# A folded gate/value/decay product in 12 deep matmuls instead of 18 shallow ones

## The chip, the cores and the metric

The kernel runs on one core of a Trainium2 chip. The metric is the device time of one execution in microseconds (us). The engines that matter are TensorE (PE; its weight loads are listed apart as PEld), VectorE (DVE), ScalarE (ACT), GpSimd (POOL) and SyncE (SP), which issues the DMAs. Each engine works through its own list of instructions in order; semaphores make one wait for another.

## The reference, cut to what matters

The program turns 4 x 1024 token numbers into embeddings (three sine layers, a linear map `wo`, `bo`), runs a gated recurrence and a gated feed-forward layer on them, and then a second feed-forward layer. The part that the change touches is the projection of the normalised embedding onto gate, value and decay:

```python
out = (einsum(sines, wo) + bo) * impulse_scale * active      # sines: 64 per token
h = layernorm(out)
xn = h * rsqrt(mean(h * h) + 1e-6) * rms_mix_w
g = einsum('bsd,ed->bse', xn, Wg) + bg
v = einsum('bsd,ed->bse', xn, Wv) + bv
d = einsum('bsd,ed->bse', xn, Wd) + bd
x_scan = sigmoid(g) * tanh(v);  a = 0.001 + 0.998 * sigmoid(d)
# h_t = a_t * h_(t-1) + x_scan_t, along the sequence
```

Since `out` is linear in the 64 sines and a constant, the three projections are computed as one product of a folded weight (65 x 768) with 65 rows per token: 64 scaled sines and one scale row. Each factor is split into a part `hi`, rounded to the matmul's type, and the remainder `lo`; the product is the sum of hi x hi, lo x hi and hi x lo.

## The kernel before, in words

The 4096 tokens go in 8 chunks of 512. Iteration i of the main body works on three chunks at once: the recurrence of chunk i, the gated layer of chunk i-1, and the second feed-forward layer of chunk i-1 and i-2. Iterations 0 and 1 are written out, 2 to 7 are a loop of two per turn, 8 and 9 drain the pipeline. The order on each engine is fixed by its code; there is no scheduler.

The folded weight is made once, in iteration 0: TensorE multiplies the centred embedding matrix with the loaded weights into two PSUM banks (`fold_weights`, line 467), ScalarE copies each half rounded into `wc_hi` (`folded_hi`, 658), and DVE subtracts to get `wc_lo` (`folded_lo`, 867).

In each chunk, TensorE spreads the tokens' scales over the rows of a PSUM bank (`spread_scales`, 475), DVE multiplies them with the sines into `xs` (`scaled_sines`, 944), ScalarE copies `xs` rounded into `xs_hi` (764), and DVE subtracts to get `xs_lo` (`scaled_sines_lo`, 949). TensorE then computes six tiles of 128 x 512 (`folded_product`, 482), three matmuls each, and ScalarE takes each through a tanh (770). The tiles rotate through four PSUM banks, `mmb`; before a bank is written again TensorE waits for the engine that empties it (`bank_free`). The matmul of `folded_product` is 65 rows deep:

```python
terms = [(wc[a][:, cols], xsp[b][:]) for a, b in ((0, 0), (1, 0), (0, 1))]
for n, (lhs, rhs) in enumerate(terms):
    mm = pe.matmul(dst, lhs, rhs, start=n == 0, stop=n == len(terms) - 1)
```

Around it in iteration i: on TensorE the last three output products of the gated layer stand ahead (`swiglu_out`, 511), and behind it two quarters of the down projection of chunk i-2 (`down`, 522), the transposes of the normalised chunk i-1 (`to_columns`, 488, which waits for `xn3_rdy`), a third quarter, and the transposes of the recurrence's result (622). On DVE, behind `scaled_sines_lo` come the last piece of the interpolation for chunk i-2 (`values`, 897 and 900), the residual sum of chunk i-1 (986, which waits for the last `swiglu_out`), its statistics (921, 926), the product of gate and value (1002, which waits for line 770), the first half of the recurrence (1011), and `third_norm` (955), which writes the `xn` that line 488 transposes. GpSimd turns the decay's tanh into a factor (358) and takes the root of the variances that `third_norm` uses (399). `split_lo` (859) and `whole_lo` (874) prepare other weights on DVE in iteration 0.

Of the kernel before, what the change touches and what calls it, by code (L numbers as in the profile page):

```python
# [20 lines left out]
F32 = mybir.dt.float32  # L21
# [6 lines left out]
P = 128  # L28
# [25 lines left out]
def tower(nc, ids, ids_rows, w_sine, w_emb, impulse, vectors, w_gvd, w_gu, w_out, f_w1, f_w2, f_b2,  # L54
# [12 lines left out]
    with ExitStack() as ctx:  # L67
# [20 lines left out]
        x3 = place["x3"].rearrange("p (b n) -> p b n", b=2)  # L88
        xs = place["xn"][0:HB, 0:CH]
        embc = x3[0:HB, 1, 0:D]  # L90
        embt = x3[:, 1, D:D + KD * (HB + 1)].rearrange("p (k n) -> p k n", k=KD)
        h3 = place["h3"].rearrange("p (b t d) -> p b t d", b=2, d=D)
# [35 lines left out]
        wgu, wout = pair("wgu", KD, 2 * FS * P), [sb("wout", [P, FS, D])]  # L128
        wc = [sb(f"wc_{s}", [HB, 3 * D], F32R) for s in ("hi", "lo")]
        xsp = [sb(f"xs_{s}", [HB, CH], F32R) for s in ("hi", "lo")]  # L130
        emb_st = sb("emb_st", [HB, 6])
        emb_mv = sb("emb_mv", [HB, 2])
        wf1, wf2 = pair("wf1", KD, FF * P), pair("wf2", FF, D)
# [71 lines left out]
        x3_rdy, h_rdy, xs_hi, gvd_th, sq_rdy, t3_hi = (stage(n, k) for n, k in (  # L205
            ("x3_rdy", 1), ("h_rdy", 1), ("xs_hi", 1), ("gvd_th", NG), ("sq_rdy", 1),
            ("t3_hi", KD)))
# [94 lines left out]
        def _(sp):  # L302
# [30 lines left out]

        NIDS, NTOKLOAD, NSMALL = 16 * 2, 16 * 2, 16 * 3


        @block.gpsimd
        def _(pool):
# [9 lines left out]
            pool.wait_ge(s_const, 7)  # L348
            nc.gpsimd.memset(x3[HID:HID + 1, 0], 1.0).then_inc(s_const, 1)
            pool.wait_ge(s_fold, 2)  # L350
            nc.gpsimd.memset(x3[HID:HID + 1, 1], 1.0).then_inc(s_const, 1)
            pool.wait_ge(s_const, 9)

# [68 lines left out]
        def _(pe):  # L422
# [29 lines left out]
            def fold_transpose():  # L452

                pe.wait_ge(s_center, 3)
                for k in range(KD):
                    mm = pe.transpose(trb[0][:, k * P:k * P + HB], embc[:, k * P:(k + 1) * P], ident[0:HB, 0:HB])
                mm.then_inc(s_emb_t, 1)

            def fold_weights():

                pe.wait_ge(s_emb_s, 1)
                pe.wait_ge(loads["gvd"], 16)
                pe.wait_ge(s_tok_t, 2 * NPAIR + 2)
                src = st_gvd.rearrange("p (k n) -> p k n", k=KD)
                for half in range(2):
                    for k in range(KD):
                        mm = pe.matmul(mmb[half][0:HB, 0:GW], embt[:, k, 0:HB], src[:, k, half * GW:(half + 1) * GW],  # L467
                                       start=k == 0, stop=k == KD - 1)
                    mm.then_inc(s_fold, 1)
# [72 lines left out]
            def body(i, first, pair_):  # L542
                if active(first, 0):
                    if first == 0:
                        pe.wait_ge(loads["small"], NSMALL)
                        pe.wait_ge(s_const, 8)
                        fold_transpose()
                    wait(pe, h3_rdy, i - 1, 2, behind=1)
                    if first == 1:
                        pe.wait_ge(s_const, 9)  # L550
                    embed(i, first)
                    if first == 0:
                        fold_weights()
# [88 lines left out]
        def _(act):  # L642
# [75 lines left out]
            def body(i, first, pair_):  # L718
# [86 lines left out]
        def _(dve):  # L805
# [19 lines left out]
            for n in range(3 * NPAIR):  # L825
# [7 lines left out]
                if n == NPAIR:  # L833
# [9 lines left out]

                    V.bn_stats(emb_st[:], wemb[0:HB, :]).then_inc(s_center, 1)
# [3 lines left out]
                    V.tensor_scalar(embc[:], wemb[0:HB, :], emb_mv[:, 0:1], None, ALU.subtract).then_inc(s_center, 1)  # L848
            dve.wait_ge(s_emb_t, 1)
            for k in range(KD):  # L850
                ins = V.tensor_scalar(embt[:, k, 0:HB], trb[0][:, k * P:k * P + HB], norm_w[:, 0, k:k + 1], None, ALU.mult)
            ins.then_inc(s_emb_s, 1)
# [76 lines left out]
            def body(i, first, pair_):  # L929
# [170 lines left out]
```

## Time and profile before

| | us |
|---|---|
| median of 3 runs | 518.72 |
| the runs | 517.27, 518.72, 518.93 |
| the profiled execution | 517.49 |
| its span, first to last instruction | 515.7 |
| mean granted TensorE clock in it, as a share of 2.4 GHz | 0.962 |

A row of the page's first part gives an engine's busy time, its share of the span and its number of instructions. A timeline row gives start, length, engine, line, operation, the tile written and the tile read, how many instructions are merged, and in brackets the idle time of the engine ahead and what ended it. Matmuls are pipelined, so the distance of two starts, not the length, is what one costs. The chain of waits lists start, length, engine and line of the work that the end of the program hangs on. A table by stretches lists length, then busy time and instructions of each engine, the granted clock of TensorE (1.00 is 2.4 GHz, 0.50 is 1.2 GHz), and the share and rate of DMA.

### The profile page before, as it was taken

Reading aid. Unit: us, or ns where it says so; the run is one execution under the profiler, and the core shown is the slowest. Engines: PE = TensorE matmul, PEld = TensorE weight load, DVE = VectorE, ACT = ScalarE, POOL = GpSimd, SP = SyncE. Lnnn points to the kernel's source line nnn. Section 1 sums busy time; section 2 is a strip of 40 time slices with the busy share of each in tenths; the row PEclk is TensorE's granted clock in tenths of the full one; section 3 lists DMA queues with packets and bytes.
Section 4 is the critical chain, followed back from the end, with each engine's and each line's share of the span. In section 5 each row is a group of like instructions: output and inputs, shape, how many; then the busy total and the mean of one; then the engine's idle time right before and its main releaser. Section 6 shows DMA issues by size and latency. Waiting matters only on the chain.

```text
span 515.7 us, 6982 instructions
## 1 busy us (share of the span) xinstructions
PE 482.7 (94%) x2356; PEld 396.1 (77%) x2356; DVE 397.2 (77%) x647; ACT 278.3 (54%) x436; POOL 120.9 (23%) x150
## 2 busy tenths in 40 slices
PE   7867999889999999999999999999999999999954
PEld 4325678568898888888897889888988888789844
DVE  5845664668996899689977998789968996896595
ACT  4876412498147933685348714891478335930580
POOL 1041630221522062205121332205220621000000
PEclk8875999999999999999999999999999999999996
DMA  8600000000001000100001000100010001000101
GB/s 250 210 1 1 0 0 1 0 2 1 0 2 42 0 2 0 42 1 0 0 0 41 0 0 0 41 0 0 0 41 0 0 0 37 4 1 2 41 0 41
DMA packets 7855, 10.34 MB, mean 20 GB/s; under 512 B 733, under 2 KB 6942, under 8 KB 7838
## 3 DMA queue, kind: packets, MB, share of 16 engines
q1 hardware_dynamic: 7838, 10.12, 6.0%
q8 instruction: 9, 0.15, 0.1%
q14 instruction: 8, 0.07, 0.0%
HBM read 5.93 MB, written 4.19 MB: 20 GB/s over the span
## 4 chain that ended last, share of the span: by engine, by line
PE 77%; DVE 13%; ACT 6%; issue 1%; DMA 1%; POOL 0%; POOLq 0%; SPq 0%; DVEq 0%; ACTq 0%
PE bank L495 37%; PE bank L511 16%; PE bank L522 9%; PE bank L482 6%; PE bank L488 3%; PE bank L622 2%; PE bank L447 2%; DVE wf_lo L874 1%; DVE arena L891 1%; DVE arena L897 1%; DVE arena L888 1%; DVE arena L916 1%; DVE bank L910 1%; DVE arena L831 1%; PE bank L467 1%
## 5 line engine op out<-in xcount | busy, mean ns | idle before, releaser
L511 PE MATMUL bank<-wout,sw 128*128 128x256 f32 x384 | 88.1, 379 | 0.0
L495 PE MATMUL bank<-xt_a_hi,wgu_hi 128*128 128x512 f32 x192 | 81.3, 423 | 4.2 <-DVE xt_a_lo L880 1.8
L511 PEld LDWEIGHTS bank<-wout,sw 128*128 128x128 f32 x384 | 72.2, 190 | 10.3
L495 PE MATMUL bank<-xt_a_hi,wgu_lo 128*128 128x512 f32 x192 | 75.6, 394 | 0.0
L495 PE MATMUL bank<-xt_a_lo,wgu_hi 128*128 128x512 f32 x192 | 75.5, 393 | 0.0
L743 ACT ACTIVATE arena<-bank 128x512 f32<-128x512 f32 x48 | 28.4, 593 | 79.3 <-PE bank L495 78.9
L888 DVE TENSOR_TENSOR arena<-arena 128x1024 f32<-128x1024 f32 x32 | 44.0, 1374 | 22.3 <-ACT arena L686 22.3
L785 ACT ACTIVATE arena<-bank,vecs 128x512 int16<-128x512 f32 x64 | 42.6, 679 | 33.0 <-PE bank L495 33.0
L522 PE MATMUL bank<-wf_hi,ffn 128*128 128x256 f32 x224 | 54.5, 283 | 0.0
L522 PE MATMUL bank<-wf_lo,ffn 128*128 128x256 f32 x224 | 53.6, 279 | 0.0
L495 PE MATMUL bank<-xt_b_hi,wf_hi 128*128 128x512 f32 x128 | 52.5, 410 | 0.7
L495 PE MATMUL bank<-xt_b_hi,wf_lo 128*128 128x512 f32 x128 | 50.6, 395 | 0.0
L495 PE MATMUL bank<-xt_b_lo,wf_hi 128*128 128x512 f32 x128 | 50.6, 395 | 0.0
L770 ACT ACTIVATE arena<-bank,vecs 128x512 f32<-128x512 f32 x48 | 32.7, 688 | 26.3 <-PE bank L482 26.3
L495 PEld LDWEIGHTS bank<-xt_a_hi,wgu_hi 128*128 128x128 f32 x192 | 36.5, 190 | 13.0 <-issue 3.9
L495 PEld LDWEIGHTS bank<-xt_a_lo,wgu_hi 128*128 128x128 f32 x192 | 36.5, 190 | 7.9
L522 PEld LDWEIGHTS bank<-wf_lo,ffn 128*128 128x128 f32 x224 | 42.1, 188 | 0.5
L522 PEld LDWEIGHTS bank<-wf_hi,ffn 128*128 128x128 f32 x224 | 42.0, 188 | 0.5
L495 PEld LDWEIGHTS bank<-xt_a_hi,wgu_lo 128*128 128x128 f32 x192 | 36.4, 190 | 7.2
L965 DVE SCALAR_TENSOR_TENSOR arena<-arena,bank 128x512 f32<-128x512 f32 x48 | 32.5, 676 | 11.9 <-ACT arena L743 11.9
L891 DVE TENSOR_TENSOR arena<-arena 128x1024 f32<-128x1024 f32 x32 | 39.3, 1229 | 1.1
L897 DVE SCALAR_TENSOR_TENSOR arena<-arena 128x1024 f32<-128x1024 f32 x32 | 39.0, 1220 | 0.4
(118 smaller groups left out, 905.9 us busy)
## 6 DMA issues: line engine op xcount, KB each, us to landing
out<-arena SPq DMA_DIRECT2D x7, 512.0 KB, 2.9
arena<-f_w SPq DMA_DIRECT2D x2, 1024.0 KB, 13.0
arena<-w_gu SPq DMA_DIRECT2D x1, 1536.0 KB, 8.4
arena<-w_gvd SPq DMA_DIRECT2D x1, 768.0 KB, 5.0
arena<-w_out SPq DMA_DIRECT2D x1, 768.0 KB, 10.1
out<-arena SPq DMA_DIRECT2D x2, 256.0 KB, 2.1
arena<-ids SPq DMA_DIRECT2D x2, 128.0 KB, 3.6
arena<-w_sine SPq DMA_DIRECT2D x1, 192.0 KB, 3.8
```

The costliest lines, as they stand in the source:

```text
L482: mm = pe.matmul(dst, lhs, rhs, start=n == 0, stop=n == len(terms) - 1)
L488: mm = pe.transpose(trb[k][:, t * P:(t + 1) * P], src[:, t, k * P:(k + 1) * P], ident[:])
L495: mm = pe.matmul(dst, lhs, rhs, start=n == 0, stop=n == len(terms) - 1)
L511: mm = pe.matmul(dst, sw[:, a, rows_], wout[0][:, f, :], start=f == 0 and t % 2 == 0, stop=f == FS - 1 and t % 2 == 1, skip_group_check=True)
L522: mm = pe.matmul(mmb[use % 4][:, t % 2 * D:(t % 2 + 1) * D], ffn[:, b, t * P:(t + 1) * P], wf2[e][:, b, :], start=b == 0 and e == 0, stop= ...
L743: nc.scalar.activation(th[:, f % 2], mmb[(GU0 + 2 * f) % 4][:], ACT.Tanh, scale=0.5).then_inc(th_rdy[0], 1)
L770: nc.scalar.activation(gvd[:, g, k], mmb[(GVD0 + n) % 4][:], ACT.Tanh, bias=gvd_b[:, g, k:k + 1], scale=1.0 if g == 1 else 0.5).then_inc(g ...
L785: nc.scalar.activation(num[:, b], src, ACT.Identity, bias=f1_b[:, b:b + 1]).then_inc(num_rdy[0], 1)
L888: V.tensor_tensor(g[:, 1], g[:, 1], g[:, 0], ALU.subtract).then_inc(diff_rdy[0], 1)
L891: V.tensor_tensor(g[:, 1], g[:, 1], num2[:, q], ALU.mult).then_inc(prod_rdy[0], 1)
L897: V.scalar_tensor_tensor(out=g[:, 0], in0=g[:, 1], scalar=1.0 / SEG, in1=g[:, 0], op0=ALU.mult, op1=ALU.add).then_inc(interp_rdy[0], 1)
L965: V.scalar_tensor_tensor(out=th[:, f % 2], in0=th[:, f % 2], scalar=1.0, in1=gate, op0=ALU.add, op1=ALU.mult).then_inc(sg_rdy[0], 1)
```

## The change

Two row blocks are stacked so that one matmul does the work of more than one. The tiles `wc_hi`, `wc_lo`, `xs_hi`, `xs_lo` of 65 rows become `wc_main`, `wc_rest`, `xs_main`, `xs_rest` of 128 rows. `xs_main` holds the rounded sines in rows 0 to 63 and their remainders in rows 64 to 127, against `wc_main` with the rounded weights twice. `xs_rest` holds the rounded sines again in its first 64 rows, against the weights' remainders, and scale rows in rows 64 to 127, whose weights in `wc_rest` hold the bias as rounded part and remainder; rows 96 and up of `xs_rest` are replaced by remainders. All six tiles then take two matmuls of 128 rows, 12 instead of 18.

To fill the tiles, ScalarE makes two copies per chunk instead of one, DVE two subtractions instead of one, and DVE's `scaled_sines` works on 128 rows. In iteration 0, ScalarE's `folded_hi` has three copies per half instead of one, and DVE's `folded_lo` three pieces per half instead of one. The fold's transposes, scalings and products are 128 wide instead of 65. SyncE issues two more loads of one row, behind a wait for a fill, and GpSimd fills 64 rows instead of one.

```diff
+        wc_main, wc_rest = (sb(f"wc_{s}", [P, 3 * D], F32R) for s in ("main", "rest"))
+        xs_main, xs_rest = (sb(f"xs_{s}", [P, CH], F32R) for s in ("main", "rest"))
...
-            sp.dma_start(wemb[0:HID + 1, :], w_emb).then_inc(loads["small"], 16)
+            sp.wait_ge(s_const, 8)
+            sp.dma_start(wemb[0:HB, :], w_emb).then_inc(loads["small"], 16)
+            sp.dma_start(wemb[HB:HB + 1, :], w_emb[HID:HB, :]).then_inc(loads["small"], 16)
+            sp.dma_start(wemb[96:97, :], w_emb[HID:HB, :]).then_inc(loads["small"], 16)
...
-            nc.gpsimd.memset(x3[HID:HID + 1, 0], 1.0).then_inc(s_const, 1)
+            nc.gpsimd.memset(wemb[HID:, :], 0.0).then_inc(s_const, 1)
+            pool.wait_ge(s_const, 8)
+            nc.gpsimd.memset(x3[HID:, 0], 1.0).then_inc(s_const, 1)
...
             def folded_product(dst, cols):
-                terms = [(wc[a][:, cols], xsp[b][:]) for a, b in ((0, 0), (1, 0), (0, 1))]
-                for n, (lhs, rhs) in enumerate(terms):
-                    mm = pe.matmul(dst, lhs, rhs, start=n == 0, stop=n == len(terms) - 1)
-                return mm
+                pe.matmul(dst, wc_main[:, cols], xs_main[:], start=True, stop=False)
+                return pe.matmul(dst, wc_rest[:, cols], xs_rest[:], start=False, stop=True)
...
-                    wait(pe, xs_hi, i, 1)
+                    wait(pe, xs_hi, i, 2)
...
             def folded_hi():
-                    ins = nc.scalar.activation(wc[0][:, half * GW:(half + 1) * GW], mmb[half][0:HB, 0:GW], ACT.Copy)
+                    cols = slice(half * GW, (half + 1) * GW)
+                    for part in range(2):
+                        nc.scalar.activation(wc_main[part * HID:(part + 1) * HID, cols], mmb[half][0:HID, 0:GW], ACT.Copy)
+                    ins = nc.scalar.activation(wc_rest[HID:, cols], mmb[half][HID:, 0:GW], ACT.Copy)
...
-                    nc.scalar.activation(xsp[0][:], xs, ACT.Copy).then_inc(xs_hi[0], 1)
+                    nc.scalar.activation(xs_rest[:], xs, ACT.Copy).then_inc(xs_hi[0], 1)
+                    nc.scalar.activation(xs_main[0:HID], xs[0:HID], ACT.Copy).then_inc(xs_hi[0], 1)
...
             def folded_lo():
-                    V.tensor_tensor(wc[1][:, cols], mmb[half][0:HB, 0:GW], wc[0][:, cols].bitcast(F32),
-                                    ALU.subtract).then_inc(s_wlo_v, 1)
+                    V.tensor_tensor(wc_rest[HID:HB + 1, cols], mmb[half][HID:HB + 1, 0:GW],
+                                    wc_rest[HID:HB + 1, cols].bitcast(F32), ALU.subtract).then_inc(s_wbias, 1)
+                    V.tensor_tensor(wc_rest[0:HID, cols], mmb[half][0:HID, 0:GW], wc_main[0:HID, cols].bitcast(F32),
+                                    ALU.subtract)
+                    dve.wait_ge(s_wbias, half + 1)
+                    V.tensor_copy(wc_rest[HID:HB, cols], mmb[half][HID:HB, 0:GW]).then_inc(s_wlo_v, 1)
...
-                    V.tensor_tensor(xs, trb[0][0:HB, :], x3[0:HB, parity], ALU.mult).then_inc(xs_rdy[0], 1)
+                    V.tensor_tensor(xs, trb[0][:], x3[:, parity], ALU.mult).then_inc(xs_rdy[0], 1)
...
-                    V.tensor_tensor(xsp[1][:], xs, xsp[0][:].bitcast(F32), ALU.subtract).then_inc(xs_lo[0], 1)
+                    V.tensor_tensor(xs_main[HID:], xs[0:HID], xs_rest[0:HID].bitcast(F32), ALU.subtract)
+                    V.tensor_tensor(xs_rest[96:], xs[96:], xs_rest[96:].bitcast(F32), ALU.subtract).then_inc(xs_lo[0], 1)
```

On DVE, in an iteration of the loop, the place between the last product of the gated layer (`sw`) and the statistics (`BN_STATS`) reads before as follows; `ISA` and `REGISTER_ALU` rows belong to the waits of the loop:

```order
L970 TENSOR_TENSOR sw<-arena,bank 128x512
L240 ISA
L944 TENSOR_TENSOR arena<-bank,arena 65x512
L949 TENSOR_TENSOR xs_lo<-arena,xs_hi 65x512
L897 SCALAR_TENSOR_TENSOR arena<-arena 128x1024
L900 TENSOR_SCALAR ffn<-arena 128x1024
L240 REGISTER_ALU
L986 TENSOR_TENSOR arena<-bank,arena 128x512 x2
L921 BN_STATS st<-arena 128x6 x4
```

The same place on DVE now, with the changed kernel's own line numbers:

```order
L983 TENSOR_TENSOR sw<-arena,bank 128x512
L241 ISA
L956 TENSOR_TENSOR arena<-bank,arena 128x512
L241 ISA
L961 TENSOR_TENSOR xs_main<-arena,xs_rest 64x512
L962 TENSOR_TENSOR xs_rest<-arena,xs_rest 32x512
L909 SCALAR_TENSOR_TENSOR arena<-arena 128x1024
L912 TENSOR_SCALAR ffn<-arena 128x1024
L241 REGISTER_ALU
L999 TENSOR_TENSOR arena<-bank,arena 128x512 x2
L933 BN_STATS st<-arena 128x6 x4
```

Nothing has changed its place; one instruction more stands between the scaled sines and `values`.

On ScalarE in iteration 0, between the embedding (`act_s`) and the first tanh (`bank,vecs`), the rows before are:

```order
L731 ACTIVATE arena<-bank,act_s 128x256 x4
L658 ACTIVATE wc_hi<-bank 65x384 x2
L650 ACTIVATE wgu_hi<-arena,vecs 128x1536 x2
L666 ACTIVATE arena<-sines 64x512
L648 ACTIVATE wout<-arena 128x1536
L764 ACTIVATE xs_hi<-arena 65x512
```

And now:

```order
L738 ACTIVATE arena<-bank,act_s 128x256 x4
L664 ACTIVATE wc_main<-bank 64x384 x2
L665 ACTIVATE wc_rest<-bank 64x384
L664 ACTIVATE wc_main<-bank 64x384 x2
L665 ACTIVATE wc_rest<-bank 64x384
L654 ACTIVATE wgu_hi<-arena,vecs 128x1536 x2
L673 ACTIVATE arena<-sines 64x512
L652 ACTIVATE wout<-arena 128x1536
L771 ACTIVATE xs_rest<-arena 128x512
L772 ACTIVATE xs_main<-arena 64x512
```

Four copies more stand ahead of `wgu_hi`, and one more behind `xs_rest`.

## Rows read from the trace of the kernel before

**Rows 1.** The page's first part: busy us, share of the span, instructions.
```profile
PE 482.7 (94%) x2356; PEld 396.1 (77%) x2356; DVE 397.2 (77%) x647; ACT 278.3 (54%) x436; POOL 120.9 (23%) x150
```
**Rows 2.** Chain of waits, in chunk 0 and in a loop iteration (chunk 6): start, length, what.
```profile
37.63 8.03 PE bank L482 x18
...
363.27 4.11 PE bank L482 x18
367.38 3.77 PE bank L522 x32
```
**Rows 3.** Timeline of DVE in the loop iteration of chunk 6.
```profile
358.44 0.68 DVE L965 SCALAR_TENSOR_TENSOR arena<-arena,bank 128x512 f32<-128x512 f32 x1
359.21 0.69 DVE L970 TENSOR_TENSOR sw<-arena,bank 128x512 f32<-128x512 f32 x1
...
361.27 0.69 DVE L949 TENSOR_TENSOR xs_lo<-arena,xs_hi 65x512 fp32r<-65x512 f32 x1 [0.78 <-ACT xs_hi L764]
361.88 1.22 DVE L897 SCALAR_TENSOR_TENSOR arena<-arena 128x1024 f32<-128x1024 f32 x1
...
366.86 1.28 DVE L1002 SCALAR_TENSOR_TENSOR arena<-arena 128x512 f32<-128x512 f32 x2
...
369.20 1.64 DVE L955 TENSOR_SCALAR arena<-arena,mv,rstd 128x256 f32<-128x256 f32 x4
```
**Rows 4.** Timeline of TensorE and of ScalarE in the same iteration.
```profile
370.99 1.04 PE L488 MATMUL bank<-ident,arena 128*128 128x128 f32 x8
...
364.01 4.09 ACT L770 ACTIVATE arena<-bank,vecs 128x512 f32<-128x512 f32 x6 [2.77 <-PE bank L482]
...
385.34 1.25 ACT L785 ACTIVATE arena<-bank,vecs 128x512 int16<-128x512 f32 x2
```
**Rows 5.** Timeline of DVE in the iteration of chunk 2.
```profile
147.03 1.61 DVE L1002 SCALAR_TENSOR_TENSOR arena<-arena 128x512 f32<-128x512 f32 x2
```
**Rows 6.** Timeline of DVE in the iteration of chunk 1.
```profile
87.66 1.29 DVE L986 TENSOR_TENSOR arena<-bank,arena 128x512 f32<-128x512 f32 x2 [2.97 <-PE bank L511]
...
90.79 1.64 DVE L1002 SCALAR_TENSOR_TENSOR arena<-arena 128x512 f32<-128x512 f32 x2
...
93.54 1.61 DVE L955 TENSOR_SCALAR arena<-arena,mv,rstd 128x256 f32<-128x256 f32 x4
```
**Rows 7.** Timeline of ScalarE and SyncE in the start-up and chunk 0.
```profile
30.67 0.49 ACT L658 ACTIVATE wc_hi<-bank 65x384 fp32r<-65x384 f32 x1 [1.21 <-PE bank L467]
31.05 3.03 ACT L650 ACTIVATE wgu_hi<-arena,vecs 128x1536 fp32r<-128x1536 f32 x2
...
2.59 0.45 SPq L310 DMA_DIRECT2D wemb<-w_emb  x1
```
**Rows 8.** Timeline of TensorE: idles of 1.7 to 2.6 us behind the start-up.
```profile
95.21 0.98 PE L488 MATMUL bank<-ident,arena 128*128 128x128 f32 x7 [1.83 <-DVE arena L955]
...
114.70 0.59 PE L495 MATMUL bank<-xt_a_hi,wgu_hi 128*128 128x512 f32 x1 [1.75 <-DVE xt_a_lo L880]
...
498.00 0.39 PE L536 MATMUL bank<-wf_hi,ffn 128*128 128x256 f32 x1 [2.50 <-DVE ffn L900]
...
502.71 0.38 PE L536 MATMUL bank<-wf_hi,ffn 128*128 128x256 f32 x1 [2.56 <-DVE ffn L900]
```
**Rows 9.** Four stretches behind and around these idles: busy, then TensorE's granted clock.
```profile
95.00:99.00 4.00, 3.74 (x21) 2.46 (x22) 3.08 (x6) 1.08 (x2) 0.00 (x0) 1.00 0.00 0
115.00:118.00 3.00, 3.00 (x8) 2.30 (x7) 2.31 (x2) 1.08 (x2) 0.00 (x0) 0.50 0.03 5
495.00:503.00 8.00, 2.94 (x23) 2.53 (x22) 7.83 (x10) 6.19 (x7) 0.00 (x0) 1.00 0.00 0
504.00:507.00 3.00, 1.40 (x8) 1.10 (x6) 2.90 (x4) 0.00 (x0) 0.00 (x0) 0.51 0.00 0
```
**Rows 10.** Chain of waits: first matmuls of line 495 in the iterations of chunks 2 and 3.
```profile
114.70 10.06 PE bank L495 x36
...
171.45 8.19 PE bank L495 x36
```

More of the change, by code:

```diff
@@ L88, in tower @@
         x3 = place["x3"].rearrange("p (b n) -> p b n", b=2)
-        xs = place["xn"][0:HB, 0:CH]
-        embc = x3[0:HB, 1, 0:D]
-        embt = x3[:, 1, D:D + KD * (HB + 1)].rearrange("p (k n) -> p k n", k=KD)
+        xs = place["xn"][:, 0:CH]
+        embc = x3[:, 1, 0:D]
+        embt = x3[:, 1, D:D + KD * P].rearrange("p (k n) -> p k n", k=KD)
         h3 = place["h3"].rearrange("p (b t d) -> p b t d", b=2, d=D)
@@ L128, in tower @@
         wgu, wout = pair("wgu", KD, 2 * FS * P), [sb("wout", [P, FS, D])]
[L129 to L132, printed above, removed]
+        wc_main, wc_rest = (sb(f"wc_{s}", [P, 3 * D], F32R) for s in ("main", "rest"))
+        xs_main, xs_rest = (sb(f"xs_{s}", [P, CH], F32R) for s in ("main", "rest"))
+        emb_st = sb("emb_st", [P, 6])
+        emb_mv = sb("emb_mv", [P, 2])
         wf1, wf2 = pair("wf1", KD, FF * P), pair("wf2", FF, D)
@@ L190, in tower @@
         s_wlo_v = sem("weights_lo_vector")
+        s_wbias = sem("folded_bias_lo")
         s_wlo_p = sem("weights_lo_pool")
@@ L205, in tower @@
         x3_rdy, h_rdy, xs_hi, gvd_th, sq_rdy, t3_hi = (stage(n, k) for n, k in (
-            ("x3_rdy", 1), ("h_rdy", 1), ("xs_hi", 1), ("gvd_th", NG), ("sq_rdy", 1),
+            ("x3_rdy", 1), ("h_rdy", 1), ("xs_hi", 2), ("gvd_th", NG), ("sq_rdy", 1),
             ("t3_hi", KD)))
@@ L332, in _ @@
             sp.wait_ge(stored[0], 16 * (NCH + 2))
-        NIDS, NTOKLOAD, NSMALL = 16 * 2, 16 * 2, 16 * 3
+        NIDS, NTOKLOAD, NSMALL = 16 * 2, 16 * 2, 16 * 5
         @block.gpsimd
@@ L348, in _ @@
             pool.wait_ge(s_const, 7)
-            nc.gpsimd.memset(x3[HID:HID + 1, 0], 1.0).then_inc(s_const, 1)
+            nc.gpsimd.memset(wemb[HID:, :], 0.0).then_inc(s_const, 1)
+            pool.wait_ge(s_const, 8)
+            nc.gpsimd.memset(x3[HID:, 0], 1.0).then_inc(s_const, 1)
             pool.wait_ge(s_fold, 2)
-            nc.gpsimd.memset(x3[HID:HID + 1, 1], 1.0).then_inc(s_const, 1)
-            pool.wait_ge(s_const, 9)
+            nc.gpsimd.memset(x3[HID:, 1], 1.0).then_inc(s_const, 1)
+            pool.wait_ge(s_const, 10)
             def decay(c, k):
@@ L455, in fold_transpose @@
                 for k in range(KD):
-                    mm = pe.transpose(trb[0][:, k * P:k * P + HB], embc[:, k * P:(k + 1) * P], ident[0:HB, 0:HB])
+                    mm = pe.transpose(trb[0][:, k * P:(k + 1) * P], embc[:, k * P:(k + 1) * P], ident[:])
                 mm.then_inc(s_emb_t, 1)
@@ L466, in fold_weights @@
                     for k in range(KD):
-                        mm = pe.matmul(mmb[half][0:HB, 0:GW], embt[:, k, 0:HB], src[:, k, half * GW:(half + 1) * GW],
+                        mm = pe.matmul(mmb[half][:, 0:GW], embt[:, k], src[:, k, half * GW:(half + 1) * GW],
                                        start=k == 0, stop=k == KD - 1)
@@ L545, in body @@
                         pe.wait_ge(loads["small"], NSMALL)
-                        pe.wait_ge(s_const, 8)
+                        pe.wait_ge(s_const, 9)
                         fold_transpose()
@@ L549, in body @@
                     if first == 1:
-                        pe.wait_ge(s_const, 9)
+                        pe.wait_ge(s_const, 10)
                     embed(i, first)
@@ L842, in _ @@
                     V.tensor_scalar(f1_b[:], f1_b[:], QUANT, None, ALU.mult).then_inc(s_vecs, 1)
-                    V.bn_stats(emb_st[:], wemb[0:HB, :]).then_inc(s_center, 1)
+                    V.bn_stats(emb_st[:], wemb[:]).then_inc(s_center, 1)
                     dve.wait_ge(s_center, 1)
@@ L847, in _ @@
                     dve.wait_ge(s_center, 2)
-                    V.tensor_scalar(embc[:], wemb[0:HB, :], emb_mv[:, 0:1], None, ALU.subtract).then_inc(s_center, 1)
+                    V.tensor_scalar(embc[:], wemb[:], emb_mv[:, 0:1], None, ALU.subtract).then_inc(s_center, 1)
             dve.wait_ge(s_emb_t, 1)
             for k in range(KD):
-                ins = V.tensor_scalar(embt[:, k, 0:HB], trb[0][:, k * P:k * P + HB], norm_w[:, 0, k:k + 1], None, ALU.mult)
+                ins = V.tensor_scalar(embt[:, k], trb[0][:, k * P:(k + 1) * P], norm_w[:, 0, k:k + 1], None, ALU.mult)
             ins.then_inc(s_emb_s, 1)
@@ L941, in scaled_sines @@
                     wait(dve, bc_mm, i, 1)
-                    wait(dve, xs_hi, i, 1, behind=1)
+                    wait(dve, xs_hi, i, 2, behind=1)
                     wait(dve, t3_mm, i, KD, behind=1)
-                    V.tensor_tensor(xs, trb[0][0:HB, :], x3[0:HB, parity], ALU.mult).then_inc(xs_rdy[0], 1)
+                    V.tensor_tensor(xs, trb[0][:], x3[:, parity], ALU.mult).then_inc(xs_rdy[0], 1)
                 def scaled_sines_lo():
                     wait(dve, xs_hi, i, 1)
-                    V.tensor_tensor(xsp[1][:], xs, xsp[0][:].bitcast(F32), ALU.subtract).then_inc(xs_lo[0], 1)
+                    V.tensor_tensor(xs_main[HID:], xs[0:HID], xs_rest[0:HID].bitcast(F32), ALU.subtract)
+                    V.tensor_tensor(xs_rest[96:], xs[96:], xs_rest[96:].bitcast(F32), ALU.subtract).then_inc(xs_lo[0], 1)
                 def third_norm(c):
```

## The prediction

> **What bounds the kernel now.** I read the page first: TensorE has matmuls in flight for 94% of the span and VectorE (DVE) is busy for 77% [rows 1]. That alone would say that fewer matmuls mean less time. The chain of waits in one loop iteration seems to agree: it runs through the 18 matmuls of the folded product (4.11 us) and the 32 of the down projection with no other engine between them, up to 367.38 + 3.77 = 371.15 [rows 2], where the transposes of line 488 follow. So I looked at the instruction before which a TensorE that is early would have to wait. Line 488 transposes `xn`, which DVE writes at line 955 (third_norm). Its last piece ends at 369.20 + 1.64 = 370.84 [rows 3]; the first transpose starts at 370.99 [rows 4]. Where TensorE did stand waiting for the same tile, in chunk 1, it started 0.06 us after the tile was written (93.54 + 1.61 = 95.15 against 95.21) [rows 6, 8]. So 0.09 us separates the two engines: the matmuls are the path by that much and no more.
>
> DVE itself is full ahead of this point. From line 965 at 358.44 to the end of line 955 it does one thing after another; its only idle time is the 0.78 us at line 949, for ScalarE's copy `xs_hi`, and that copy waits for DVE's own line 944. So a DVE instruction added between 949 and 955 moves 955 by its whole price. The iterations of chunks 3 to 7 (five) repeat this within 0.05 us; chunks 0, 1 and 2 differ and come separately.
>
> **The change part by part.** *TensorE, every chunk.* 18 matmuls become 12. In the loop one costs 4.11 / 18 = 0.228 us [rows 2], so 6 fewer are worth 1.37 us per chunk, where TensorE is what is waited for. I take a matmul of 128 rows to cost what one of 65 costs. The 12 need 6 banks, of which only 4 exist at once; ScalarE empties them at line 770. Two activations of a bank back to back (line 785) take 1.25 us [rows 4], 0.63 each; TensorE will offer a bank every 0.46. The fifth product is issued 4 x 0.46 = 1.83 us after the first, when the first bank has been free for over half a microsecond (0.46 + 0.63), so I cost the bank waits at nothing; if that cover were gone, their time would only come out of the wait at line 488 below. Six activations begin 0.23 earlier and take 3 x 1.25 = 3.75 instead of 4.09 us: they end some 0.6 us earlier.
>
> *ScalarE, every chunk.* One more copy, `xs_main`, of half the rows. It stands behind the copy DVE waits for and in front of activations that wait 2.77 us for TensorE [rows 4]; that idle time hides it in the loop.
>
> *DVE, every chunk.* The one subtraction of line 949 becomes two, the second on 32 rows. Duration does not follow the rows here: 65 x 512 at line 949 takes 0.69, as 128 x 512 does at line 970 [rows 3]. The price lies between two rows. From 949 to its successor 897 is 0.61 us, with the end of one over the beginning of the next. From 965 to 970, which waits for 965's result, is 0.77. No row shows two instructions on different starting rows of a tile without a wait between. I take the middle, no overlap: two full 0.69 and a little, 1.38 for the pair instead of 0.61, so +0.77; the bounds are +0.61 and 2 x 0.77 - 0.61 = +0.93. The Trainium skill (VectorE: DVE Perf Modes, section "Two Vector instructions with no wait between them") says that an instruction whose operands start in another group of 32 partitions than those in front of it begins only when all earlier ones have finished. No run here shows that yet; by it the price is +0.77 or a little above, and without it +0.61, which makes 0.8 us less in the five iterations.
>
> Behind the pair on DVE stand lines 897 and 900, which write `ffn` for the down projection: TensorE wants it only after the 12 matmuls, some 2 us after it is written. The pair itself ends near 361.27 + 1.38 = 362.7, before TensorE is through line 511 (363.27 in [rows 2]), so the folded product starts no later.
>
> *Chunks 3 to 7.* TensorE reaches line 488 1.37 earlier, DVE 0.77 later. The transposes start when DVE is done: +0.77 less the margin of 0.09, and about 0.02 for restarting, makes **+0.70 per iteration, 5 x 0.70 = +3.5 us**. TensorE's saving turns into a wait of 1.37 + 0.70 = 2.07 us. Nothing behind line 488 gives it back: scan, transposes and FFN products all hang on one of the two engines, and DVE's full stretch in the next iteration begins from a product of TensorE.
>
> *Chunk 2.* Here DVE had a wait in front of the second line 1002: 1.61 us for the pair [rows 5] against 1.28 without a wait [rows 3]. The earlier activations take these 0.33 away: 0.77 - 0.33 - 0.09, **about +0.3**.
>
> *Chunk 1.* DVE idles 2.97 us for TensorE ahead of line 986 [rows 6], which swallows the added subtraction. The pair at line 1002 takes 1.64, again with a wait for the activations; at 1.28 line 955 and with it line 488 come **0.36 earlier**.
>
> *Chunk 0, start-up.* ScalarE's copies of the folded weights become three per half. Those of the first half fit into its idle time; the two added ones of the second half cost 31.05 - 30.67 = 0.38 each [rows 7], and everything behind them on ScalarE, `xs_hi` too, comes 0.76 later. With DVE's 0.77 the product starts 1.53 later. Its matmuls run at 8.03 / 18 = 0.446 us [rows 2], at the lower clock level, so six fewer save 2.68. The rest waits for the last of them: **-1.15**. DVE's four extra pieces for the weights lie beside ScalarE's copies of the other weights, and line 944 behind them still ends before ScalarE comes to `xs_hi`: nothing, and at most their own 4 x 0.6 if that cover were gone. The two added row loads hold up every later load in SyncE's queue by their issue, 0.45 us each [rows 7]; the three sine layers run meanwhile, so nothing again, and 0.9 at most. GpSimd's larger fills come before anything else wants them.
>
> Sum without the clock: 3.5 + 0.3 - 0.36 - 1.15 = **+2.3 us**.
>
> *The clock.* The wait of 2.07 us in five iterations is new, and a wait can cost more than itself. The trace has four idles of this size: after 1.75 us before 114.70 and after the 2.56 before 502.71 the granted clock was found at 0.50 and 0.51, the lower level of 1.2 GHz; after the 1.83 before 95.21 and through the 2.50 before 498.00 it stayed at 1.00, 2.4 GHz [rows 8, 9]. Two of four. The price of one fall is in the chain of waits: 36 matmuls of line 495 took 10.06 us behind the idle at 114.70 and 8.19 in the iteration after [rows 10], 1.87 us. Five new idles at that share give two to three falls; I count two, +3.7. Those in chunk 1 (its idle grows to 1.83 + 1.37 - 0.36 = 2.84) and before 114.70 are as uncertain as they were, and I leave them as they are. The bounds are none and five (+9.4).
>
> The profiled execution took 517.49 us (span 515.70 and 1.79 around it), 1.2 below the median of 518.72. 517.49 + 2.3 + 3.7 = **523.5 us**, 0.9% over the median.
>
> **The rivals.** *A: the same waits, but the clock stays up.* Then only +2.3, 519.8 us. For it: one of the two idles that left the clock alone was longer than 2.07 us [rows 8, 9]. Against it: five in a row would have to.
> *B: the clock falls in four or five of the iterations.* 517.49 + 2.3 + 4.5 x 1.87 = 528.2.
> *C: faster.* If what really sets line 955 is not DVE's order but the activations of line 770, hidden in the durations of line 1002 as in chunks 1 and 2, then their coming 0.6 us earlier pulls 955 forward. It decides from a hidden wait of more than 0.77 + 0.09. If TensorE then keeps its 1.37 in six iterations, the time is 517.49 - 1.15 - 0.36 - 8.2 = 507.8; if half, about 512. Against it: in the loop the pair takes 1.28, the sum of two free ones, so there is no such wait.
>
> **How the numbers follow.** Forecast 0.50, with one to three falls 521.7 to 525.4; A 0.28; B 0.12; C 0.10. The range leaves out C and the upper half of B: 517.8 to 527.5; its low end is A with the lower price of the subtraction and one fall fewer in start-up. About 0.3%, 1.6 us, is what a measurement here can tell from no change. Faster is C, 0.10; same is most of A, 0.20; slower is the forecast, B and the rest of A, 0.70.
>
> **What would show it.** Right, if line 488 waits about 2 us for line 955's successor in five iterations, loop iterations last about 55.6 us or more instead of 54.9, two subtractions and the way to 897 take about 1.4 us, the fold takes 2.75 us in the loop, chunk 0's product starts near 39.1, and the granted clock dips behind some of these waits. Wrong, if TensorE runs into line 488 without a wait, if the second subtraction is much shorter than 0.61, or if the waits are there and the time still falls.

## The result and the profile after

| | before | after |
|---|---|---|
| median, us | 518.61 (4 runs, 517.27 to 518.93) | 524.17 (4 runs, 523.84 to 524.69) |
| ratio, 95% interval | 1 | 1.0119 (1.0095 to 1.0143) |
| profiled execution, its span, us | 517.49, 515.7 | 523.95, 522.2 |
| mean granted clock | 0.962 | 0.956 |

The changed kernel is 1.2% slower, 5.6 us, and the interval lies clear of 1. The first part of its page answers [rows 1]:

```profile
PE 474.4 (91%) x2308; PEld 390.8 (75%) x2308; DVE 406.3 (78%) x659; ACT 281.1 (54%) x448; POOL 121.2 (23%) x151
```

TensorE did lose work: 48 matmuls and 8.3 us of busy time. DVE gained 12 instructions and 9.1 us. The line numbers move: the folded product is now in lines 486 and 487, the transposes in 492 (before 488), `scaled_sines` in 956 (944), the two subtractions in 961 and 962 (949), `values` in 909 and 912 (897, 900), the product of gate and value in 1015 (1002), `third_norm` in 968 (955).

DVE's timeline in chunk 6, which answers [rows 3] (start, length, engine, line, operation, shapes, idle time ahead):

```profile
364.16 0.69 DVE L983 TENSOR_TENSOR sw<-arena,bank 128x512 f32<-128x512 f32 x1
364.76 0.68 DVE L956 TENSOR_TENSOR arena<-bank,arena 128x512 f32<-128x512 f32 x1
366.22 0.69 DVE L961 TENSOR_TENSOR xs_main<-arena,xs_rest 64x512 fp32r<-64x512 f32 x1 [0.78 <-ACT xs_rest L771]
366.92 0.69 DVE L962 TENSOR_TENSOR xs_rest<-arena,xs_rest 32x512 fp32r<-32x512 f32 x1
367.64 1.23 DVE L909 SCALAR_TENSOR_TENSOR arena<-arena 128x1024 f32<-128x1024 f32 x1
...
372.63 1.26 DVE L1015 SCALAR_TENSOR_TENSOR arena<-arena 128x512 f32<-128x512 f32 x2
...
374.95 1.63 DVE L968 TENSOR_SCALAR arena<-arena,mv,rstd 128x256 f32<-128x256 f32 x4
```

From the start of the subtraction to `values` it is 367.64 - 366.22 = 1.42 us, where it was 0.61: the second subtraction costs 0.81. The idle 0.78 us ahead of it is still there, and nothing else in the stretch got shorter.

TensorE at the transposes, which answers [rows 4] and [rows 8]: the timeline in chunks 2 to 7. In brackets stands the idle time ahead and who ended it.

```profile
151.27 1.28 PE L492 MATMUL bank<-ident,arena 128*128 128x128 f32 x8 [2.15 <-DVE arena L968]
208.48 1.09 PE L492 MATMUL bank<-ident,arena 128*128 128x128 f32 x8 [2.01 <-DVE arena L968]
264.04 1.40 PE L492 MATMUL bank<-ident,arena 128*128 128x128 f32 x8 [1.97 <-DVE arena L968]
321.06 1.09 PE L492 MATMUL bank<-ident,arena 128*128 128x128 f32 x8 [1.81 <-DVE arena L968]
376.63 1.35 PE L492 MATMUL bank<-ident,arena 128*128 128x128 f32 x8 [1.98 <-DVE arena L968]
433.65 1.09 PE L492 MATMUL bank<-ident,arena 128*128 128x128 f32 x8 [1.80 <-DVE arena L968]
```

Before, TensorE ran into these transposes in chunks 3 to 7 without a wait; now it stands for about 2 us in each, always for `third_norm`. The distances of these starts, one loop iteration each, are 57.21, 55.56, 57.02, 55.57 and 57.02 us; before all five were 54.87 or 54.88. So there are two kinds of iteration, 0.69 longer and 2.15 to 2.34 longer. What tells them apart is the table by stretches behind those waits (length, busy time and instructions of the five engines, then the granted clock), for chunks 2 to 7:

```profile
151.00:156.00 5.00, 4.73 (x28) 4.73 (x29) 4.13 (x7) 1.20 (x2) 0.00 (x0) 0.66 0.00 0
208.00:212.00 4.00, 3.52 (x32) 3.52 (x33) 3.78 (x7) 1.09 (x2) 0.00 (x0) 1.00 0.00 0
264.00:268.00 4.00, 3.96 (x21) 3.96 (x22) 3.83 (x6) 1.20 (x2) 0.00 (x0) 0.58 0.00 0
320.00:324.00 4.00, 2.94 (x26) 2.94 (x27) 3.82 (x8) 1.09 (x2) 0.00 (x0) 1.00 0.00 0
376.00:382.00 6.00, 5.37 (x33) 5.37 (x34) 4.92 (x9) 1.19 (x2) 0.00 (x0) 0.72 0.00 0
433.00:437.00 4.00, 3.35 (x29) 3.35 (x30) 3.79 (x7) 1.09 (x2) 0.00 (x0) 1.00 0.00 0
```

Behind the waits of chunks 2, 4 and 6 the clock fell to 1.2 GHz for a while, behind those of 3, 5 and 7 it stayed at 2.4 GHz. The length of the idle does not sort them: 1.97 us was followed by a fall, 2.01 was not.

Where the 6.45 us of span went, from the starts of the transposes, of the first matmuls of line 495 (499 now) in the iteration of chunk 2 (114.70, now 115.07) and of `scaled_sines` on DVE behind them (139.77, now 139.40):

| stretch | change, us |
|---|---|
| chunk 0 | -0.24 |
| chunk 1, to the transposes | -0.35 |
| chunk 1, the clock behind its wait of 2.79 us | +0.96 |
| chunk 2, fall of the clock at 114.70 that is not there now | -0.74 |
| chunk 2, DVE | +0.15 |
| chunks 3 to 7, DVE, 5 x 0.69 | +3.45 |
| chunks 3, 5, 7, the falls behind the waits of 2, 4, 6 (1.65 + 1.46 + 1.46) | +4.57 |
| behind the transposes of chunk 7 | -1.34 |

The last row is a matter of the clock too. At the end TensorE mostly waits for DVE, and in every trace here the clock stands at 1.2 GHz for some us there. Counted from the last transposes of `third_norm` that time came 4.8 us earlier after the change, and the last burst of matmuls (from 515.12) was back at 2.4 GHz; before, the last one (from 507.43) began at 1.2 GHz.

### The profile page after: what moved, and what is told of

It is laid out like the page before. It is cut to its first block and busy times, and to the rows that moved or that the text cites. A ratio compares the mean times of both kernels' runs of the same rounds, so it can differ in the third digit from the quotient of the medians.

```text
span 522.2 us, 6913 instructions
## 1 busy us (share of the span) xinstructions
PE 474.4 (91%) x2308; PEld 390.8 (75%) x2308; DVE 406.3 (78%) x659; ACT 281.1 (54%) x448; POOL 121.2 (23%) x151
## 5 line engine op out<-in xcount | busy, mean ns | idle before, releaser
L526 PE MATMUL bank<-wf_hi,ffn 128*128 128x256 f32 x224 | 58.2, 297 | 0.0
L526 PE MATMUL bank<-wf_lo,ffn 128*128 128x256 f32 x224 | 57.0, 291 | 0.0
L526 PEld LDWEIGHTS bank<-wf_hi,ffn 128*128 128x128 f32 x224 | 45.3, 202 | 0.7
L526 PEld LDWEIGHTS bank<-wf_lo,ffn 128*128 128x128 f32 x224 | 45.1, 201 | 0.4
L778 ACT ACTIVATE arena<-bank,vecs 128x512 f32<-128x512 f32 x48 | 29.0, 696 | 16.7 <-PE bank L487 16.6
```

What stands on the lines that cost most here:

```text
L526: mm = pe.matmul(mmb[use % 4][:, t % 2 * D:(t % 2 + 1) * D], ffn[:, b, t * P:(t + 1) * P], wf2[e][:, b, :], start=b == 0 and e == 0, stop= ...
L778: nc.scalar.activation(gvd[:, g, k], mmb[(GVD0 + n) % 4][:], ACT.Tanh, bias=gvd_b[:, g, k:k + 1], scale=1.0 if g == 1 else 0.5).then_inc(g ...
```

## The experiments

The theory: the wait has changed sides. DVE's stretch from the scaled sines to `third_norm` now sets the loop, its price is the second subtraction, and the idle time that TensorE gets from its shorter product brings falls of the clock on top. The rivals: the 12 deep matmuls or their bank waits cost time themselves; or the falls of the clock are the whole price. Every ratio is to the kernel before, measured beside the run. Medians of the kernel before stood at 517.4 to 517.6 us beside these runs. Single executions start up to 2 us earlier or later, before the first sine (21.3 to 23.6 us on ScalarE, in kernels of either kind), so I go by loop steps, the distances from transposes to transposes, and by the medians of several runs.

**12 matmuls and nothing else.** The kernel before, without the product hi x lo:

```diff
-                terms = [(wc[a][:, cols], xsp[b][:]) for a, b in ((0, 0), (1, 0), (0, 1))]
+                terms = [(wc[a][:, cols], xsp[b][:]) for a, b in ((0, 0), (1, 0))]
```

> The kernel before with only two of the three products per tile: 12 matmuls of 65 rows instead of 18, everything on ScalarE and DVE as before (the hi x lo product is left out, so the result lacks that remainder). My theory: DVE sets the start of line 488 and did so before within 0.09 us, so TensorE's 1.37 us per chunk turns into a wait of about 1.3 us there; loop iterations stay at 54.8 to 54.9 us, chunks 0 to 2 give 1 to 2 us back, total 516 to 518 us if the clock does not fall. Rival: TensorE is the bound; 8 x 1.37 us come off, about 508 us.

513.1 us, ratio 0.9924 (0.9893 to 0.9954). TensorE's timeline in chunk 6:

```profile
366.29 1.09 PE L488 MATMUL bank<-ident,arena 128*128 128x128 f32 x8 [1.09 <-DVE arena L955]
```

With nothing added to DVE, five loop steps average 54.75 us instead of 54.87. Six matmuls fewer, 1.37 us, bring 0.12; nearly all the rest is the wait of 1.09 us. That is the margin between the two engines measured directly, and it is as small as the prediction had read it. The time fell more than the 516 to 518 us that I had expected, but outside the loop: the transposes of chunk 0's recurrence (line 622) start at 46.70 instead of 48.68, those of line 488 in chunk 1 at 92.88 instead of 95.21, and in this execution no fall stands at the start of chunk 2.

**The second subtraction and nothing else.** The kernel before with a subtraction of 32 x 512 behind line 949 on rows 96 to 127, whose result nobody reads:

```diff
+                    V.tensor_tensor(spare[96:], sines3[96:, 0], sines3[96:, 1], ALU.subtract)
```

> The kernel before, 18 matmuls, with one added DVE subtraction of 32 x 512 on rows 96 to 127 behind line 949, whose result nobody uses. My theory: the pair takes 1.42 us to its successor instead of 0.61, so line 488 comes about 0.75 us later in each of chunks 3 to 7, some 0.5 in chunk 2 and 0.7 in chunk 0: 518.6 + 4.9 = 523.5 us, with TensorE waits of under 0.8 us and no fall of the clock there. Rival: the loss in the changed kernel is the clock's alone and DVE has room for the instruction: 518.6 us, nothing lost.

522.33 us, ratio 1.0076 (1.0052 to 1.0101): two thirds of the loss with all 18 matmuls in place. Loop steps average 55.59, +0.72, against +0.69 in the undisturbed steps of the changed kernel. DVE's timeline in chunk 6:

```profile
365.18 0.69 DVE L950 TENSOR_TENSOR xs_lo<-arena,xs_hi 65x512 fp32r<-65x512 f32 x1 [0.78 <-ACT xs_hi L765]
365.89 0.69 DVE L951 TENSOR_TENSOR spare<-sines 32x512 f32<-32x512 f32 x1
366.60 1.23 DVE L898 SCALAR_TENSOR_TENSOR arena<-arena 128x1024 f32<-128x1024 f32 x1
```

The pair takes 1.42 us again. TensorE's waits are 0.43 to 0.61 us here, and the clock does not fall behind any of them.

**The same subtraction on rows 0 to 31.** One edit against the run above, `spare[0:32]` and `sines3[0:32]` in place of `96:`.

> The kernel before with an added DVE subtraction of 32 x 512 behind line 949 as in the earlier run, but on rows 0 to 31 instead of 96 to 127, so that the starting row is the same as its neighbours'. If the change of the starting row keeps instructions from overlapping, the distance from 949 to 897 falls from 1.42 to 1.22 us and the iteration from 55.59 to about 55.4 us; total about 1 us under the earlier run's 522.3. If the starting row has no effect: 1.42 and 55.59 again.

519.18 us, ratio 1.0032 (1.0009 to 1.0055); loop steps 55.37. The same view:

```profile
363.41 0.69 DVE L950 TENSOR_TENSOR xs_lo<-arena,xs_hi 65x512 fp32r<-65x512 f32 x1 [0.77 <-ACT xs_hi L765]
364.02 0.67 DVE L951 TENSOR_TENSOR spare<-sines 32x512 f32<-32x512 f32 x1
364.62 1.20 DVE L898 SCALAR_TENSOR_TENSOR arena<-arena 128x1024 f32<-128x1024 f32 x1
```

364.62 - 363.41 = 1.21: the instruction costs 0.60 when it begins on the same row as its neighbours and 0.81 when it begins on row 96. The steps differ by 0.22, so 1.1 us of the 3 us between the two medians are explained; the rest I put down to the scatter of the start-up, without having shown it.

**The changed kernel without the second subtraction.** The remainder of the scale rows is left out.

```diff
-                    V.tensor_tensor(xs_main[HID:], xs[0:HID], xs_rest[0:HID].bitcast(F32), ALU.subtract)
-                    V.tensor_tensor(xs_rest[96:], xs[96:], xs_rest[96:].bitcast(F32), ALU.subtract).then_inc(xs_lo[0], 1)
+                    V.tensor_tensor(xs_main[HID:], xs[0:HID], xs_rest[0:HID].bitcast(F32), ALU.subtract).then_inc(xs_lo[0], 1)
```

> The changed kernel without DVE's second subtraction, line 962 (the remainder of the scale rows is left out: those rows keep the rounded scale in its place). My theory: line 968 comes only about 0.1 us later than before the change instead of 0.8, because the one that is left still begins and ends without overlap; iterations of 54.9 to 55.0 us where the clock holds, TensorE waits of about 1.4 us instead of 2, 517 to 520 us depending on how often the clock falls. Rival: it is the clock or ScalarE's second copy that costs, and the time stays near 524.

517.96 us, ratio 1.0006 (0.9991 to 1.0020), level with the kernel before. Loop steps are 54.86, and TensorE waits 1.12 to 1.37 us at its transposes, in chunk 6:

```profile
372.45 1.09 PE L492 MATMUL bank<-ident,arena 128*128 128x128 f32 x8 [1.24 <-DVE arena L967]
```

So all that the 12 deep matmuls save in the loop is stood off there. They cost nothing of their own in it, and waits of this length brought no fall. Outside the loop this kernel does not get what the kernel with 12 matmuls alone got: its median is 4.9 us higher, and its steps account for 0.6 of that. In the two traces the transposes of line 622 in chunk 0 come 2.1 us later behind the first sine, and a fall stands at the start of chunk 2 in the one and not in the other; the rest of the distance is not taken apart.

**The waits filled.** The changed kernel with more matmuls on TensorE ahead of the transposes; nobody reads the result of these matmuls, which the helper `keep_warm` issues:

```diff
-                    keep_warm(rowb[1], WARM[2], sines3[:, 0])
+                    keep_warm(rowb[1], WARM[2] + 2, sines3[:, 0])
+                elif active(first, 1) and first < NCH:
+                    wait(pe, h3_rdy, i - 1, 2)
+                    keep_warm(rowb[1], 2, sines3[:, 0, 0:384])
```

> The changed kernel with matmuls whose result nobody uses ahead of the transposes of line 492: two of 384 columns in each iteration of chunks 2 to 7, and two more of 512 in chunk 1. They only fill TensorE's wait for DVE. My theory: the wait stays DVE's (iterations about 0.7 us longer than before), but the granted clock stays at 1.00 through chunks 1 to 7; three falls of 1.5 us and one of 1.0 go, about 518.8 us. Rival: the falls cost nothing beside DVE's wait, 524 us as without the fill; or the fill itself is in the way, over 524.

520.18 us, ratio 1.0042 (1.0022 to 1.0061). The waits shrink to 0.49 to 0.87 us, all five loop steps lie between 55.43 and 55.65, and no fall is seen between 60 and 505 us. TensorE's timeline in chunk 3:

```profile
208.86 1.09 PE L492 MATMUL bank<-ident,arena 128*128 128x128 f32 x8 [0.70 <-DVE arena L971]
```

So of the 1.19% about 0.77 go with the idle time and its falls, and 0.42 are left. These are what DVE's longer stretch costs less what the shorter product gains in the first chunks: with 18 matmuls the same subtraction cost 0.76%. Both halves of the theory stand, and neither rival is enough by itself. The time is 1.4 us above the 518.8 that I had expected, and the runs do not show why.

**The second subtraction on GpSimd**, which has nothing to do at this point; TensorE waits for both engines.

```diff
+                    nc.gpsimd.tensor_tensor(xs_rest[96:], xs[96:], xs_rest[96:].bitcast(F32), ALU.subtract).then_inc(row_lo[0], 1)
...
-                    V.tensor_tensor(xs_rest[96:], xs[96:], xs_rest[96:].bitcast(F32), ALU.subtract).then_inc(xs_lo[0], 1)
```

> The changed kernel with DVE's second subtraction (line 962, 32 rows) given to GpSimd, which idles there; TensorE waits for both halves. My theory: DVE's stretch is as long as in the run without that subtraction, loop iterations near 54.9 us instead of 55.55, TensorE still waits 1.2 us at line 492; total about 518 us, as the kernel before. Rival: GpSimd's piece ends later than TensorE's output products and the folded product starts later; that eats up to 1.2 us of the wait for nothing and costs beyond it.

527.6 us, ratio 1.0178 (1.0150 to 1.0206): I was wrong, it is the slowest of all. GpSimd's and DVE's timelines in chunk 6:

```profile
368.83 1.70 POOL L403 TENSOR_TENSOR xs_rest<-arena,xs_rest 32x512 fp32r<-32x512 f32 x1 [5.54 <-ACT xs_rest L779]
```
```profile
369.44 2.18 DVE L917 SCALAR_TENSOR_TENSOR arena<-arena 128x1024 f32<-128x1024 f32 x1
371.65 0.69 DVE L920 TENSOR_SCALAR ffn<-arena 128x1024 fp32r<-128x1024 f32 x1
```

While GpSimd's subtraction runs, DVE's next instruction takes 2.18 us instead of 1.23. DVE is spared 0.81 and pays 0.95. Its steps of 55.75 to 55.98 us, and one of 57.38 with a fall, follow from that. Four falls stand in this trace ahead of the tail, behind the wait of chunk 1, at line 495 in chunk 2 and behind the waits of chunks 5 and 7 (1.86 us each), and they are part of the 527.6 us. The Trainium skill (SBUF — State Buffer, section "Who interferes with whom") says that a DVE instruction with two SBUF inputs and a GpSimd instruction that reads SBUF exclude each other, and the later one blocks until the first is done. The rows agree: DVE's instruction ends 371.62 - 370.53 = 1.09 after GpSimd's, nearly its whole length.

**The order on DVE.** Ahead of the subtractions DVE idles 0.78 us for ScalarE's copy. The first instruction of `values` does not need that copy. Three kernels move it there, one edit on top of the kernel before, of the GpSimd variant, and of the changed kernel:

```diff
                         scaled_sines()
+                    if active(first, 2):
+                        values_sum(i - 2, FP - 1)
                     if active(first, 0):
                         scaled_sines_lo()
                     if active(first, 2):
-                        values(i - 2, FP - 1)
+                        values_round(i - 2, FP - 1)
```

> The kernel before with the same change of order on DVE and nothing else (18 matmuls). My theory: before, TensorE works through to line 488 with DVE 0.09 us ahead of it, so a DVE that is 0.7 us earlier gives nothing in chunks 3 to 7; iterations stay at 54.87 us, total within 0.7 us of the kernel before. Rival: DVE alone was the bound before too, then 6 x 0.7 us come off, about 514 us.

On the kernel before: 517.16 us, ratio 0.9989 (0.9970 to 1.0008), steps still 54.87. DVE's stretch only runs into the next wait for TensorE, 0.57 us ahead of the residual sum (line 986, here 996), in chunk 6:

```profile
362.99 1.29 DVE L996 TENSOR_TENSOR arena<-bank,arena 128x512 f32<-128x512 f32 x2 [0.57 <-PE bank L511]
```

Without the shorter product TensorE is the bound, and a faster DVE is worth nothing.

> The run before, and DVE does the first instruction of values (line 909, 1.22 us) ahead of line 961 instead of behind it, so that it works through the 0.78 us in which it waited for ScalarE's copy. My theory: DVE is the bound, so each loop iteration loses about 0.7 us: 54.2 us, TensorE's wait at line 492 falls to 0.5 us, total about 514 us, faster than both kernels. Rival: ScalarE, GpSimd or TensorE set the start of line 492 next, and the time stays near 518.

On the GpSimd variant: 518.95 us, ratio 1.0025 (0.9999 to 1.0052), steps 54.98 to 55.23, not the 514 that I expected. The collision has only moved on to the other DVE instruction, in chunk 6:

```profile
360.90 1.64 DVE L977 TENSOR_TENSOR xs_main<-arena,xs_rest 64x512 fp32r<-64x512 f32 x1
```

It took 0.69 in the changed kernel, and GpSimd's subtraction runs from 360.63 to 362.00 beside it.

> The changed kernel with one edit: the first instruction of the last interpolation piece (values, 128x1024, 1.23 us) stands ahead of the two subtractions, where DVE idled 0.78 us for ScalarE's copy; the second instruction stays behind them. Both subtractions stay on DVE, nothing goes to GpSimd. Theory (DVE's stretch alone makes the changed kernel slower): the idle time pays for the added subtraction, the normalisation ahead of the transposes ends about 0.8 us earlier than in the changed kernel, loop steps go from 55.5 to 54.7-54.9, TensorE still waits about 1.0-1.4 us there; with one or two falls of the clock 516 to 518 us, so level with the kernel before. Rival 1 (the waits and the clock behind them are the price, whatever DVE does): steps stay above 55.4 and the time at 521 or more. Rival 2 (the later subtractions hold up the folded product, since TensorE comes to it at 362.9 on the scale of the kernel before, and the gain is lost there): the product starts 0.4 us or more later than line 511 ends, and steps stay at 55.2 or more, about 520.

On the changed kernel itself: 517.15 us, ratio 0.9986 (0.9966 to 1.0005), steps 54.67 to 54.89. One edit takes back all of the loss. DVE's timeline in chunk 6 shows no idle time ahead of the subtractions any more, and the second one is paid out of what was idle:

```profile
361.97 0.68 DVE L964 TENSOR_TENSOR arena<-bank,arena 128x512 f32<-128x512 f32 x1
362.57 1.22 DVE L913 SCALAR_TENSOR_TENSOR arena<-arena 128x1024 f32<-128x1024 f32 x1
363.82 0.68 DVE L969 TENSOR_TENSOR xs_main<-arena,xs_rest 64x512 fp32r<-64x512 f32 x1
364.51 0.69 DVE L970 TENSOR_TENSOR xs_rest<-arena,xs_rest 32x512 fp32r<-32x512 f32 x1
365.23 0.69 DVE L920 TENSOR_SCALAR ffn<-arena 128x1024 fp32r<-128x1024 f32 x1
```

TensorE still waits 0.91 to 1.06 us in chunks 2 to 7, with no fall behind these waits:

```profile
372.97 1.09 PE L492 MATMUL bank<-ident,arena 128*128 128x128 f32 x8 [0.91 <-DVE arena L976]
```

The wait of 2.79 us in chunk 1 is there as in the changed kernel, with its fall, and a second fall stands at the start of chunk 2.

> The kernel of the run with the reordered values plus matmuls whose result nobody reads on TensorE: one of 384 columns (four passes in the trace) per iteration ahead of the transposes, two more of 512 columns in chunk 1. Theory: TensorE's wait there shrinks from about 1.2 to 0.5 us and the granted clock stays at 1.00 from 60 us to the tail; loop steps as in the unfilled one (54.7-54.9), time 0.5 to 1.5 us below it, 515 to 517. Rival (the filling matmuls end later than DVE and delay the transposes): steps 55.1 or more and a time above the unfilled one.

With one filling matmul per iteration and two in chunk 1 added: 514.88 us, ratio 0.9940 (0.9922 to 0.9959), 0.6% below the kernel before. The steps are the same (54.66 to 54.82). The gain over the unfilled one is mostly chunk 1's: its wait is 1.07 instead of 2.79 us, and from its transposes to chunk 2's it takes 152.04 - 96.35 = 55.69 us instead of 57.20. The clock did not stay up from 60 us on as expected: one fall at the start of chunk 2 (116.55) is left. Nor was the fill put into the kernel before, whose chunk 1 has a wait of 1.83 us, so how much of the 0.6% the shorter product earns and how much the fill alone would have is open.

## Why the prediction was right, point by point

The forecast was 523.5 us with +6.0 over the profiled execution; the median is 524.17 and the profiled execution went up by 6.46.

- **The margin.** Right. 0.09 us between the engines; with 12 matmuls alone the loop gained 0.12 per iteration.
- **The second subtraction.** Forecast +0.77, measured +0.81, above "no overlap" by the little that was allowed for. The rule of the Trainium skill (VectorE: DVE Perf Modes, section "Two Vector instructions with no wait between them") holds here: 0.60 on the neighbours' starting row, 0.81 on another.
- **Chunks 3 to 7.** +0.70 each forecast, +0.69 in the two undisturbed ones, +0.72 with the subtraction alone.
- **ScalarE's copy and the bank waits.** Right to cost nothing in the loop: without the second subtraction the step is 54.86, 0.11 over that of the 12 matmuls alone, and the one subtraction left takes 0.72 to the next instruction there instead of 0.61.
- **Chunk 1.** -0.36 forecast, -0.35 measured. **Chunk 2,** without the clock: +0.3 forecast, +0.15 measured.
- **Chunk 0** is the term that was mis-sized: -1.15 forecast, -0.24 measured. Rows of ScalarE, DVE and GpSimd in the changed kernel show why:

```profile
30.68 0.98 ACT L664 ACTIVATE wc_main<-bank 64x384 fp32r<-64x384 f32 x2
31.67 0.49 ACT L665 ACTIVATE wc_rest<-bank 64x384 fp32r<-64x384 f32 x1
...
42.88 1.81 DVE L867 SCALAR_TENSOR_TENSOR wgu_lo<-arena,vecs,wgu_hi 128x1536 fp32r<-128x1536 f32 x1
44.61 1.10 DVE L1015 SCALAR_TENSOR_TENSOR arena<-arena 128x512 f32<-128x512 f32 x1
45.64 2.75 DVE L1024 TENSOR_TENSOR_SCAN arena<-arena 128x512 f32<-128x512 f32 x2
...
43.26 2.94 POOL L364 TENSOR_SCALAR arena<-arena 128x512 f32<-128x512 f32 x2 [6.42 <-ACT arena L778]
```

  The three copies of the second half took 1.50 us up to the next line's activation, where one had taken 0.38 [rows 7]; that is 1.12 more and not 0.76, so the product started at 39.47, 1.84 later than before and not 1.53. The matmuls still ended earlier, the last few of them because the granted clock was at 2.4 GHz from 42.8 to 46.2, and the activations ended 1.40 us earlier. But the step "the rest waits for the last of them" was wrong, because the scans also hang on DVE. There `split_lo` (line 867, 1.81 us) stands in front of the second product of gate and value, which starts about 0.2 us after its activation is done. Then that product takes 1.10 us instead of 0.69, and the first scan 1.63 instead of 1.22, while GpSimd works on the decay (line 364, 43.26 to 46.20). They end 0.54 and 1.07 us behind one of GpSimd's two instructions each, which is nearly their own length, as in the GpSimd variant above. Before, GpSimd was idle for most of the time that they took. The scans end at 48.39 instead of 48.62. With 12 matmuls and DVE as before, the same stretch gained 1.98.
- **The clock.** Forecast two falls at 1.87 behind the five new waits of chunks 3 to 7. Two came, behind those of chunks 4 and 6, at 1.46 each; a third, 1.65, came behind the wait of chunk 2 (2.15 us), which the forecast had not counted as a wait. That makes 4.57 instead of 3.74. I had left chunk 1's idle and the one before 114.70 alone; they moved in opposite directions (+0.96 and -0.74), and the tail, which had no term, gave -1.34.
- **The sum.** Terms were off by +0.91 (chunk 0), +0.83 (the falls) and +0.96 (chunk 1's clock) on one side and by -0.74, -1.34 and -0.15 on the other. That they left less than 0.5 us between the forecast total and the measured one is luck. The direction is not: DVE's added 0.7 us per iteration and falls behind TensorE's waits were forecast, and the runs show both.
- **Rival A** (the clock stays up) did not come by itself; the filled kernel, whose clock stays up in the loop, shows its price: a ratio of 1.0042, about 2.2 us, against the +2.3 forecast. **Rival C** needed a wait hidden in line 1002; in chunk 6 the pair takes 1.26 where it took 1.28, so there was none.

## What to carry to other kernels

Before trading work between two engines, look how far the other one is behind at the place where they meet: with 0.09 us of margin, 1.37 us taken off TensorE per iteration were worth 0.12, and 0.81 put on DVE cost 0.69. A trade of that kind stops losing once the receiving engine has been given room, here by one instruction moved into idle time that the added instruction left untouched (level with the kernel before, and 0.6% below it with the waits filled), and the idle time that then appears on TensorE has to be looked at for its clock. Moving the work to a third, idle engine is no way out before a row shows that the two do not stop each other.

## What was new about the hardware

- A DVE instruction of 32 x 512 costs 0.60 us behind one that begins on the same row, and 0.81 on another starting row: both ends of it lose their overlap, 0.1 us each.
- ScalarE looks the same, though no run tested it alone: in the changed kernel copies of 64 x 384 that begin on rows 0 and 64 in turn follow one another by their whole 0.49 us, while its copies of lines 771 and 772, which both begin on row 0, follow by 0.52 at a length of 0.61, and a copy before was followed by another line's activation after 0.38 [rows 7].
- A GpSimd subtraction of 32 x 512 (1.37 to 1.70 us) stretched the DVE instruction beside it by 0.95 us both times: 1.23 to 2.18 and 0.69 to 1.64. GpSimd's decay in chunk 0 of the changed kernel stretched two by 0.41 each.
- In the changed kernel, waits on TensorE of 1.80 to 2.15 us were followed by a fall of the granted clock in three cases of six, in the GpSimd variant waits of 1.61 to 1.88 in two of six; in the other runs none of the loop's waits of up to 1.37 us was. The length does not decide: 1.97 fell and 2.01 did not. The idle of 1.59 to 1.61 us ahead of the first matmul of line 495 in chunk 2 stands in ten of the twelve traces, with a fall in seven of them, and the wait of 2.79 us in chunk 1 in five, with a fall in three. What decides these runs do not show.
